# Spreading the route sends of the last batches over the expert blocks, and moving routing into the last batch's step

**Profiler page.** One profiled execution on the slowest core, in us unless ns is written; L12 is line 12 of the kernel. 1 busy time (PEld: TensorE's weight loads), 2 busy tenths in 40 slices (PEclk: granted clock), 3 DMA queues, 4 the chain that ended last, 5 costly groups with the idle time before them and its releaser, 6 DMA issues.

```text
span 792.6 us, 17652 instructions
## 1 busy us (share of the span) xinstructions
PE 683.9 (86%) x4806; PEld 469.4 (59%) x4807; DVE 438.7 (55%) x1399; ACT 464.3 (59%) x771; POOL 414.9 (52%) x569
## 2 busy tenths in 40 slices
PE   1789986998987989889888879778999999999991
PEld 1667776777766767777676545434554554555550
DVE  3348676577787578777888364345433333333330
ACT  6688887578875877888776333223444444444440
POOL 4323266366554655675644256665555555655552
PEclk9899998799997999999998899999999999999997
DMA  6416555444356166344532436566666676666653
GB/s 189 116 47 205 166 151 100 129 148 122 104 174 147 60 168 197 113 135 128 174 112 88 115 64 81 81 70 104 108 108 110 106 119 107 117 109 113 118 112 54
DMA packets 51362, 94.53 MB, mean 119 GB/s; under 512 B 17024, under 2 KB 25344, under 8 KB 51312
## 3 DMA queue, kind: packets, MB, share of 16 engines
q1 hardware_dynamic: 34096, 60.02, 27.6%
q0 software_dynamic: 16400, 33.89, 25.4%
q10 hardware_dynamic: 816, 0.02, 0.1%
HBM read 61.89 MB, written 32.01 MB: 118 GB/s over the span
## 4 chain that ended last, share of the span: by engine, by line
DMA 27%; PE 22%; issue 14%; DVE 8%; POOL 8%; ACT 5%; POOLq 1%; ACTq 1%; DVEq 0%; SPq 0%
DMA out_rows<-ctx_raw,meta 21%; PE bank L1251 6%; PE bank L1396 5%; DMA w_raw<-in_L_ffn_w 4%; DMA ctx_raw<-xf_rows,meta 3%; PE bank L1239 3%; PE bank L1405 2%; POOL out_rows L543 2%; PE bank L1225 2%; DVE w L972 1%; PE bank L1374 1%; ACT squares L598 1%; ACT w L668 1%; POOL ctx_raw L531 1%; PE bank L1197 1%
## 5 line engine op out<-in xcount | busy, mean ns | idle before, releaser
L1396 PE MATMUL bank<-w,ctxT 128*128 x756 | 180.8, 391 | 3.0 <-DVE ctxT L1150 3.0
L543 POOL DMA_INDIRECT out_rows<-ctx_raw,meta x63 | 100.1, 1589 | 122.8 <-DMA out_rows<-ctx_raw,meta 93.3
L1251 PE MATMUL bank<-ctx_part,a_part 125*112 125x512 f16 x576 | 146.1, 402 | 10.3 <-DVE a_part L848 10.3
L1239 PE MATMUL bank<-xnT,ctxT 128*125 128x224 f16 x1152 | 126.8, 270 | 7.4 <-DVE xnT L869 5.4
L1396 PEld LDWEIGHTS bank<-w,ctxT 128*128 128x128 f16 x756 | 75.9, 100 | 83.5 <-issue 12.6
L1239 PEld LDWEIGHTS bank<-xnT,ctxT 128*125 128x125 f16 x1152 | 117.9, 143 | 8.9 <-issue 7.4
L639 ACT ACTIVATE ctxT<-bank 128x1000 f16<-128x1000 f16 x96 | 95.7, 1017 | 28.2 <-PE bank L1197 28.2
L1251 PEld LDWEIGHTS bank<-ctx_part,a_part 125*112 125x112 f16 x576 | 76.5, 138 | 56.0 <-issue 10.0
L791 ACT ACTIVATE ctxT<-bank,cols 128x256 f32<-128x256 f32 x63 | 29.9, 474 | 122.4 <-issue 93.9
L1405 PE MATMUL bank<-w2s,ctxT 128*128 x378 | 92.0, 379 | 3.5 <-DVE ctxT L1155 3.5
L531 POOL DMA_INDIRECT ctx_raw<-xf_rows,meta x66 | 66.8, 1012 | 31.3 <-issue 17.6
(11 more groups left out here) (160 smaller groups left out, 1084.6 us busy)
## 6 DMA issues: line engine op xcount, KB each, us to landing
ctx_raw<-in_ctx SPq DMA_DIRECT2D x48, 448.0 KB
w_raw<-in_L_ffn_w SPq DMA_DIRECT2D x23, 512.0 KB, 4.3
x<-in_x SPq DMA_DIRECT2D x16, 448.0 KB, 5.7
out_rows<-x SPq DMA_DIRECT2D x16, 448.0 KB, 4.7
xf_rows<-xf SPq DMA_DIRECT2D x16, 448.0 KB, 4.5
ctx_raw<-in_ctx SPq DMA_DIRECT2D x48, 52.0 KB
meta<-route_table SPq DMA_DIRECT2D x66, 1.0 KB, 2.2
ctx_raw<-xf_rows,meta POOLq DMA_INDIRECT x66, 4.2
```

What stands on the lines that cost most here:

```text
L543: g.indirect_dma_start(out=out, out_offset=bass.IndirectOffsetOnAxis(ap=meta[n][:, 0:1], axis=0), in_=y_sb[n % 2], in_offset=None, compute ...
L1239: ins = t_.matmul(dst, ctxT[u][:, hc * KD + k, c * CS:c * CS + CR], xnT[u][:, hx, k, :], start=j == 0, stop=j == KD * len(PARTS) - 1)
L1251: ins = t_.matmul(O_ps[t][0:TT, :], a_part[ha][:, c, t * TT:(t + 1) * TT], ctx_part[u][hc][:, c, :], start=c == 0 and (ha, hc) == PARTS[0] ...
L1396: ins = t_.matmul(H_ps[u][:, :], rows, w, start=m == 0, stop=m == KD * len(PARTS) - 1)
```

**Timings so far.**

| | before |
|---|---|
| median of three runs | 794.29 us (793.35 to 797.26) |
| profiled execution, its time | 794.38 us |
| span of its profile | 792.6 us |
| PE busy | 683.9 us, 86% |
| DVE busy | 438.7 us, 55% |
| ACT busy | 464.3 us, 59% |
| POOL busy | 414.9 us, 52% |
| longest line of the chain that ended last | DMA out_rows<-ctx_raw,meta, 21% of the span |

**Task.**

```python
# x (16, 224, 512), ctx (16, 750, 512); 8 experts, top 2, hidden 256
a = gelu(einsum('eth,efh->etf', layernorm(x), ctx))
x = x + tanh(g_xattn) * einsum('etf,efh->eth', a, ctx)
xf = layernorm(x)
scores = softmax(xf @ gate_w)                 # (3584, 8)
top_scores, top_idx = top_k(scores, 2)
scale = zeros.at[row, top_idx].set(top_scores)
xs = scale.T[:, :, None] * xf                 # per expert
y = (silu(xs @ w1) * (xs @ w3)) @ w2          # only the two chosen experts are not zero
x = x + tanh(g_ffn) * y.sum(over experts)
```

**Change tried.** Sends go out one by one, ahead of the block's scatter-add where they came in pairs behind it; two of them move ahead of the first gather and two under block 0. The exponentials of batches 14 and 15 are split in halves over two blocks each, that of batch 13 moves ahead of block 0. The score, top-two and rank steps of the batches before are moved into the last batch's step. In that step ScalarE runs the second gelu ahead of the weights, and TensorE the first attend ahead of a weight total. The last residual moves from ahead of the blocks to block 0, its statistics and norm to blocks 2 and 4. Three meta loads go ahead of the store of batch 14's norm.

```diff
--- before.py
+++ after.py
@@ -383,7 +383,6 @@
...
             store_rows(B - 2)
-            store_norm(B - 2)
@@ -400,7 +399,10 @@
...
-            for b in range(RING):
+            for b in range(AHEAD):
+                load_meta(b, b, b // 2)
+            store_norm(B - 2)
+            for b in range(AHEAD, RING):
                 load_meta(b, b, b // 2)
@@ -478,17 +480,26 @@
...
-            def exps(j):
+            def exps(j, halves=(0, 1)):
                 hold(pool, dl_ready, j + 1)
-                g.tensor_tensor(ex[:, :, :].rearrange("p t e -> p (t e)"), euler[:, :], dl[:, :, :].rearrange("p t e -> p (t e)"), ALU.pow).then_inc(ex_ready, 1)
-
-            def send_routes(j, v, halves=(0, 1)):
+                if len(halves) == 2:
+                    ins = g.tensor_tensor(ex[:, :, :].rearrange("p t e -> p (t e)"), euler[:, :], dl[:, :, :].rearrange("p t e -> p (t e)"), ALU.pow)
+                else:
+                    ins = g.tensor_tensor(ex[:, halves[0], :], euler[:, 0:E], dl[:, halves[0], :], ALU.pow)
+                if 1 in halves:
+                    ins.then_inc(ex_ready, 1)
+                else:
+                    seq.done(ins)
+
+            def send_routes(j, v, pieces=range(2 * TOPK)):
                 hold(pool, route_ready, j + 1)
-                for t in halves:
+                for t in range(2):
                     for k in range(TOPK):
                         m = t * TOPK + k
+                        if m not in pieces:
+                            continue
                         g.indirect_dma_start(out=table, out_offset=bass.IndirectOffsetOnAxis(ap=pos_i[v][:, m:m + 1], axis=0),
@@ -520,6 +531,7 @@
             batches(pool, step, seq, POOL_STEPS)
             inv_std(mv2, 2, mv2_ready, rstd2_ready, B - 1)
+            send_routes(B - 4, 0, (0, 1))
@@ -546,35 +558,34 @@
...
+            exps(B - 3)
+
             def between(b):
-                if b == 1:
+                if b == 0:
+                    send_routes(B - 4, 0, (2, 3))
+                elif b in (2, 3, 6, 7):
+                    send_routes(B - 3, 1, ((2, 3, 6, 7).index(b),))
+                elif b in (4, 5):
+                    exps(B - 2, (b - 4,))
+                elif b in (8, 9, 12, 13):
+                    send_routes(B - 2, 0, ((8, 9, 12, 13).index(b),))
+                elif b in (10, 11):
+                    exps(B - 1, (b - 10,))
+                elif b in (14, 15, 16, 17):
+                    send_routes(B - 1, 1, (b - 14,))
+                if b == 3:
                     inv_std(mv2, 2, mv2_ready, rstd2_ready, B)
-                    send_routes(B - 4, 0, (0,))
-                elif b == 2:
-                    exps(B - 3)
-                elif b == 3:
-                    send_routes(B - 4, 0, (1,))
-                elif b in (4, 5):
-                    send_routes(B - 3, 1, (b - 4,))
-                elif b == 6:
-                    exps(B - 2)
-                elif b in (8, 9):
-                    send_routes(B - 2, 0, (b - 8,))
-                elif b == 10:
-                    exps(B - 1)
-                elif b in (12, 13):
-                    send_routes(B - 1, 1, (b - 12,))
             def step2(b, n, lap, half):
...
                 gather(b + AHEAD, (n + AHEAD) % RING, lap + (n + AHEAD) // RING)
+                if isinstance(b, int):
+                    between(b)
                 if not (isinstance(b, int) and b == 0):
                     scatter(b - 1, (n - 1) % RING)
-                if isinstance(b, int):
-                    between(b)
             blocks(pool, step2)
@@ -746,18 +757,19 @@
             def last_step(i, u, h):
                 gelu(i, u, 0)
+                gelu(i, u, 1)
                 first_matrix(weight_squares, i, u, h)
-                gelu(i, u, 1)
                 first_matrix(weight_tot_out, i, u, h)
                 second_matrix(weight_squares, i, u, h)
-                xfT_out(i * 4, 0)
                 first_matrix(weight_high, i, u, h)
                 gelu(i, u, 2)
+                xfT_out(i * 4, 0)
+                second_matrix(late_tot_out, i, u, h)
                 xfT_out(i * 4 + 1, 1)
-                second_matrix(late_tot_out, i, u, h)
                 second_matrix(weight_high, i, u, h)
             last_step(B - 1, 1, (B - 1) // 2)
+            act.wait_ge(a_ready, B * NQ)
             a.activation(g_raw[:, 0:1], g_raw[:, 1:2], ACT.Silu).then_inc(tables_loaded, 1)
             def rows_high(b, u):
@@ -791,8 +803,8 @@
...
                     y_out(b - 1, 1 - u, half(-1))
-                if isinstance(b, int) and b in (4, 5):
-                    xfT_out((B - 1) * 4 + b - 2, b - 4)
+                if isinstance(b, int) and b in (5, 6):
+                    xfT_out((B - 1) * 4 + b - 3, b - 5)
             blocks(act, step2)
@@ -1104,13 +1116,14 @@
...
                 norm2(i - 1)
+                route_scores(i - 3, 1 - u)
                 first_matrix(weight_low, i, u, h)
+                route_top(i - 2)
                 a_low(i, u, 2)
...
             last_step(B - 1, 1, (B - 1) // 2)
-            residual(B - 1, 1)
@@ -1125,18 +1138,24 @@
             def between(b):
                 if b == 0:
+                    residual(B - 1, 1)
+                elif b in (1, 5, 10):
+                    j = B - 3 + b // 5
+                    route_pos(j, j % 2, j // 2)
+                    if b == 1:
+                        route_scores(j, j % 2)
+                elif b == 2:
                     stats2(B - 1)
-                    route_scores(B - 4, 0)
-                elif b == 1:
-                    route_top(B - 3)
-                elif b == 2:
+                elif b == 3:
+                    route_top(B - 2)
+                elif b == 4:
                     norm2(B - 1)
-                elif b in (3, 7, 11):
-                    j = B - 3 + b // 4
-                    route_pos(j, j % 2, j // 2)
-                    route_scores(j, j % 2)
-                elif b in (5, 9):
-                    route_top(B - 1 - (9 - b) // 4)
+                elif b == 7:
+                    route_scores(B - 2, 0)
+                elif b == 8:
+                    route_top(B - 1)
+                elif b == 12:
+                    route_scores(B - 1, 1)
                 elif b == 13:
@@ -1349,13 +1368,14 @@
...
                 pe.wait_ge(ctxT_ready, B * NC)
+                attend(i, u, 0)
                 first_matrix(weight_total, i, u, h)
-                attend(i, u, 0)
                 scores(i, u, 2)
                 rows_norm2(i - 1, i * 4, 0)
+                weight_total(3 * E - 1, 1, E - 1, 1)
                 attend(i, u, 1)
-                weight_total(3 * E - 1, 1, E - 1, 1)
                 rows_norm2(i - 1, i * 4 + 1, 1)
+                rank(i - 2)
                 attend(i, u, 2)
@@ -1378,7 +1398,7 @@
...
                 if isinstance(b, int):
-                    pe.wait_ge(small_ready, 4 * B - 2 if b < 4 else 4 * B - 1 if b == 4 else 4 * B)
+                    pe.wait_ge(small_ready, 4 * B - 2 if b < 5 else 4 * B - 1 if b == 5 else 4 * B)
                 if not (isinstance(b, int) and b == 0):
@@ -1412,14 +1432,14 @@
             def between(b):
-                if b in (2, 6, 10):
-                    rank(B - 3 + b // 4)
-                elif b in (4, 8):
-                    logits(B - 3 + b // 4)
-                if b in (4, 5):
+                if b in (2, 7):
+                    logits(B - 2 + b // 7)
+                elif b in (4, 9):
+                    rank(B - 2 + b // 9)
+                elif b in (5, 6):
                     pe.wait_ge(hhT_ready, b)
-                    rows_norm2(B - 1, (B - 1) * 4 + b - 2, b - 4)
-                elif b == 12:
+                    rows_norm2(B - 1, (B - 1) * 4 + b - 3, b - 5)
+                elif b == 11:
                     counts(B)
```

**Effect.** Faster: a run takes 2.5% less time than it did.

The changed kernel takes 772.15 us (median of six runs, 770.20 to 780.29) against 794.88 us (six runs, 789.37 to 798.16) for the kernel before: ratio 0.9748, 95% interval 0.9702 to 0.9794, some 20 us less.

The account below looks back on a forecast made before the run. POOL, issuing each block's gather, scatter-add, sends and exponentials, was taken to bound the early blocks. 794.3 us less 14 in the blocks and 3 at the first up gave 777 us, range 767 to 789.

Parts of the forecast that it names:

- Main cause: Early blocks on POOL: sends and exponentials cost about 26 us over the steady pace; thinning them out gains 14 us.
- the steady pace of 4.71 us: Scatter-add starts from block 14 to block 62: 226.2 us, 4.71 a block, against 6.59 in blocks 0 to 14.
- The sizes in the blocks: POOL in the early blocks: a send block 5.1 us, a half exponential 5.8, about 3 for the late norm.
- the late norm: Last residual's norm, moved into the blocks: about 3 us of the some 12 us left over the steady pace.
- the excess: Early blocks' time over the steady pace, about 26 us before; some 12 us (12 x 0.4 + 4 x 1.1 + about 3) left.
- Taking work out of the blocks: Four sends and one exponential leave the scatter-adds' way, to before and under the first block; no separate size given.
- The head: Ahead of the blocks: ScalarE's idling, TensorE's held attend and the last residual leave the path; first up starts 3 us earlier.
- 12.3 us of idle POOL: Before and under the first block, where POOL idles 12.3 us: room for four sends and one exponential.
- The other side: Blocks: sends delay scatter-add landings, all in series, some 25 us as before, second map about 3 later: 798 us; slower 0.05.
- The second map: Part of the slower case: the later routing holds up the second map by about 3 us.

**Why the prediction was right, and where its terms were off.**

The forecast was 777 us, 17 less; it is 772, and about 20 less by the ratio of 0.9748 (0.9702 to 0.9794). Point by point:

**Main cause.** The prediction said that POOL's sends and exponentials, issued in order with each block's gather and scatter-add, are what the early blocks take over the steady pace of 4.71 us, and that thinning them out gives the time back. That held. From the scatter-add of block 0 to that of block 17 it was 106.0 us before and 88.5 after, 17.5 of the 24.1 us between the two profiled spans. With 1.7 us of POOL work that moves no data added to each of twelve blocks, 10.6 us of it came back, TensorE waited for gathers 11.8 us instead of 0.4, and the ratio rose to 0.9887: POOL's time per block is the main cause. With sends in pairs, exponentials whole and all of it behind the scatter-add again, the ratio was 0.9893, so some 11 of the 20 us came back (14.5 of the 17.5 in a profile that is the slowest of its four runs). With the sends one by one but behind the scatter-add it was 0.9766, not told apart from the changed kernel in time; with pairs and whole exponentials ahead of the scatter-add 0.9880. So in the times the spreading is the larger part and the order the smaller, though the trace with the pairs is blurred by late starts of ScalarE. The rest of the 20 us, some 9 by the ratios, no run here splits up. The Trainium skill (DMA: Bandwidth & Descriptors, SWDGE vs HWDGE vs iDMA) says that for a DMA issued from GpSimd software running there builds the descriptors; the trace agrees, a send of 112 rows of 8 bytes in the blocks holding POOL for 0.95 us.

**How it reached the end of the path was not in the prediction.** It counted POOL's microseconds and stopped there. In the trace the path to the time is TensorE: behind two sends the next gather left late, TensorE waited for gathers 12.3 us (0.4 after) and was idle 14.6 us in all (4.1 after). Four of these waits, of 1.95 to 4.02 us, were each followed by an up whose twelve matmuls took 3.63 to 4.44 us instead of 2.75; the granted clock of the stretch was 0.94 instead of 1.00, and TensorE's own work took 7.0 us longer, 5.8 of them in the up matmuls. That the two levels are 1.2 and 2.4 GHz and the level follows how busy TensorE has been is what the Trainium skill says (TensorE: Matmul & The Clock Gate, Part 1: The HAM clock gate); the trace agrees in kind, with a granted clock of 0.50 from 503 to 505 us behind the longest wait, and 634 ns for the slowest of these matmuls beside a median of 379. How long a wait was did not settle it alone: with the sends behind the scatter-add again, one of 0.75 us was followed by an up of 4.21 us, and with the sends in pairs one of 3.04 us by an up of 2.75.

**The sizes in the blocks.** Forecast: 5.1 us for a block with a send, 5.8 with half an exponential, about 3 for the late norm, so 12 us of the excess left and 14 gained. Measured after: 5.10 us (mean of eleven blocks), 5.5 (mean of four), and 5.86 us for the one block with the norm and a send, 1.2 over the steady pace. From block 0 to block 16 the excess left is 84.0 - 16 x 4.71 = 8.6 us, against 26.0 before, so 17.4 gained. The norm was put too high, and a half exponential a little.

**Taking work out of the blocks.** The prediction counted the four sends and one exponential moved ahead as out of the scatter-adds' way. With the four sends put back in blocks 1 to 4, one each, the stretch rose by only 1.2 us, and the ratio was 0.9734, within the interval of the changed kernel's. Taking the sends out was worth little; the exponential was not put back alone.

**The head, the step that failed.** "I put its start 3 us earlier", for the first up, because weights, attend and residual leave its path. They did: counted from the residual of batch 14, the last weight's split began 3.0 us earlier (19.7 to 16.7 us). But the first up came only 0.9 us earlier (23.9 to 23.0 us). Two of the sends moved ahead stand before the first gather and run until 438.6 us; the gather starts at 438.9, and TensorE waits 1.7 us for it. With these two sends behind the gathers the first gather started 11.5 us after that residual instead of 14.1, the first up 3.2 us earlier still (19.8 us), and the ratio was 0.9679 (0.9633 to 0.9726, which overlaps the changed kernel's interval). So the change pays back part of its head gain in that one place. The prediction had counted 12.3 us of idle POOL as room for the sends and the exponential moved ahead. Those 12.3 us lie behind the first gathers, while two of the sends stand ahead of them and get their input only at 435.1 us, when the table rows that the first gather waits for are nearly there.

**The other side.** The fear was that a send ahead of a scatter-add only shifts the delay to its landing, 798 us. With the sends behind the scatter-add again the kernel took 773.43 us (ratio 0.9766, 0.9719 to 0.9814): it is not faster, so no such price shows. The second map, made from later routing, did not hold up block 27: blocks 17 to 62 took 211.1 us, 212.4 before.

**What is open.** The last 1.3 us of the later blocks and 0.8 of the tail in the profiled pair are within what such profiles differ by. In four of the eight profiles here ScalarE stood still for up to 5.9 us ahead of its copy of the hidden rows, with its input ready and released by nothing that the profile names; with the sends in pairs it did so three times, and this blurs the share of the pairs alone.

**What to carry to other kernels.**

An engine that issues indirect DMAs in order is a resource with microseconds per step: add up what it holds in each step (here scatter-add, gather and one send, 4.5 us with gaps, against a step of 4.7) and give each step little more than its slack, in pieces; where in the step the pieces stand mattered less here. Look for the price on the engine it starves: late gathers cost waits and then, behind four of six of them, slower matmuls. And work moved to an "idle" place must stand behind the transfers that the next stage waits for, not ahead of them.

**What the runs showed of the hardware.**

A half exponential (112 x 8) took 1.7 us of POOL, a whole one (112 x 16) 2.95 to 3.56 us: the cost goes about with the elements, so cutting it in two cost at most some 0.5 us. Ten TensorE waits of up to 1.7 us left the granted clock of their stretch at 1.00, while a stretch with waits of up to 4.0 us had 0.94; but a wait of 0.75 us was followed by an up at the lower clock in one run, and a wait of 3.04 us in another was not.
